# A gated spectral-attention block: the first pair of batches in f32, batch by batch, with another order of steps

## What was changed

Pair 0 no longer splits its attention operands: its matmuls take f32 operands (`transform32`, the f32 tables, which were loaded before as well). From its lags on it goes by batches of 64 rows: lags, top 8, softmax, transposed weights, spectrum, mix, residual, second norm and its transpose. Its gate and up take 64 tokens at a time and twice the column tiles, so each of four steps is one batch and about half the columns. All pairs: the two subtractions ahead of the exponentials come before `match_replace` (step `sub`), and exponentials and match run beside each other. One buffer of `xn_hi` and `xn_lo` is left in place of two. `ORDER` is a new order of all steps. The helper steps `warm`, `EXP_FROM_PSUM` and `NORM_ON_POOL` exist but are empty.

```diff
+BATCH_SPANS = ((0, 8), (8, 14), (0, 8), (8, 14))
+DOWN_SPANS = ((0, 4), (4, 8), (8, 11), (11, 14))
-stats1:0 rstd1:0 k_hi:0 k_lo:0 q_norm:0 stats1:1 q_hi:0 k_hi:1 q_lo:0 rstd1:1 kspec:0 k_lo:1 q_norm:1 qspec:0
+stats1:0 rstd1:0 q_norm:0 kspec:0 qspec:0 kcopy:0 stats1:1 kcopy:0.1 vspec:0 prod:0 rstd1:1 vcopy:0 prod:0.1
+lags:0 k_hi:1 q_norm:1 lags:0.1 vcopy:0.1 k_lo:1 max:0 gates:0 scales:0 sub:0 kspec:1 match:0 exp:0 k_hi:2
...
-ON_VECTOR = (("m_lo", 0, 1), ("m_lo", 0, 3), ("p_lo", 0, 1), ("q_lo", 0, 0), ("scale", 0, 0), ("scale", 0, 1),)
+ON_VECTOR = (("scale", 0, 0), ("scale", 0, 1),)
...
+                    if p == 0:
+                        pe.wait_ge(whole_first, 16)
+                        pe.wait_ge(ctx_loaded[0], 16)
                         last = transform32(banks, "even_kv", ctx_sb[:, p, :])
...
+                if step == "lags" and p == 0:
+                    pe.wait_ge(whole_loaded, 16)
+                    pe.wait_ge(prod_done, n + 1)
                     for c in range(CH):
+                        last = nc.tensor.matmul(psum[:, lag_bank(p, n), (2 * c + n) * L:(2 * c + n + 1) * L],
+                                                prod[:, e, n, c * P:(c + 1) * P],
+                                                consts32[:, WHOLE_LAG0:WHOLE_LAG0 + L], start=True, stop=True)
...
+                if step == "wspec" and p == 0:
+                    b, m = n // 2, n % 2
...
+                    nc.tensor.matmul(psum[:, w_bank(p, m, b), :], consts32[0:L, forward32(("even", "odd")[m])],
+                                     w_whole[:, b, :], start=True, stop=True).then_inc(w_spectra, 1)
...
+                if step == "mix" and p == 0:
+                    b, m = n // 2, n % 2
+                    pe.wait_ge(mixed_done, nth("mix_prod", p, 2 * m + b))
+                    last = nc.tensor.matmul(psum[rows(b), mix_bank(p, b), :], mix_matrix32(m), mixed[:, e, 2 * m + b, :],
+                                            start=m == 0, stop=m == 1)
...
+            def widen(w, bank, e, span, tok):
+                n = tok.stop - tok.start
...
+                            last = nc.tensor.matmul(psum[:, bank, a * n:(a + 1) * n], w[:, k, m * P:(m + 1) * P],
+                                                    xt[:, e, k, tok], start=(k == 0 and part == 0),
...
+                if step == "sub":
...
+                        nc.vector.tensor_tensor(lag_cols(expo, p, n), corr, top[:, :, 0:1].broadcast_to(corr.shape),
+                                                ALU.subtract)
```

More of the change, by code:

```diff
@@ L115 @@
[L115 to L124, removed]
@@ new lines @@
+mix_prod:0.2 w_hi:0.1 p_hi:1 prod:1.1 mix:0.1 q_norm:2 p_lo:1 p_hi:1.1 wspec:0.2 residual:0 q_hi:2 p_lo:1.1
+wspec:0.3 lags:1 mix_prod:0.1 rstd2:0 mix_prod:0.3 mix:0.2 k_lo:2 xn:0 max:1 xt:0 q_lo:2 mix:0.3 x_hi:0 k_hi:3
+x_lo:0 sub:1 gate:0 k_lo:3 match:1 exp:1 tanh:0 sum:1 kspec:2 up:0 residual:0.1 kcopy:2 scale:1 kcopy:2.1
+w_rows_hi:1 stats1:3 rstd2:0.1 vspec:2 w_t:1 silu:0 gate:0.1 w_rows_lo:1 vcopy:2 xn:0.1 vcopy:2.1 rstd1:3
+qspec:2 k_hi:4 xt:0.1 w_t:1.1 prod:2 tanh:0.1 up:0.1 k_lo:4 prod:2.1 p_hi:2 silu:0.1 x_hi:0.1 p_lo:2 p_hi:2.1
@@ new lines @@
+x_lo:0.1 hid:0 p_lo:2.1 wspec:1 hid:0.1 h_hi:0 mix_prod:1 h_lo:0 lags:2 mix_prod:1.1 m_hi:1 max:2 h_hi:0.1
+wspec:1.1 m_lo:1 m_hi:1.1 gate:0.2 mix_prod:1.2 m_lo:1.1 sub:2 m_hi:1.2 m_lo:1.2 match:2 up:0.2 exp:2 tanh:0.2
+h_lo:0.1 sum:2 kspec:3 mix_prod:1.3 scale:2 gate:0.3 silu:0.2 m_hi:1.3 hid:0.2 kcopy:3 m_lo:1.3 mix:1
+w_rows_hi:2 q_norm:3 mix:1.1 kcopy:3.1 w_t:2 w_rows_lo:2 mix:1.2 stats1:4 h_hi:0.2 vspec:3 residual:1 tanh:0.3
+h_lo:0.2 up:0.3 vcopy:3 vcopy:3.1 q_hi:3 silu:0.3 down:0 w_t:2.1 rstd2:1 rstd1:4 xn:1 down:0.1 hid:0.3 q_lo:3
@@ new lines @@
+x_rows_hi:1 q_norm:4 h_hi:0.3 x_t:1 h_lo:0.3 stats1:5 qspec:3 wspec:2 x_rows_lo:1 prod:3 down:0.2 prod:3.1
+p_hi:3 x_t:1.1 mix_prod:2 p_hi:3.1 p_lo:3 down:0.3 mix_prod:2.1 m_hi:2 p_lo:3.1 m_hi:2.1 wspec:2.1 out:0
+m_lo:2 lags:3 mix_prod:2.2 gate:1 m_hi:2.2 max:3 m_lo:2.1 mix_prod:2.3 rstd1:5 up:1 sub:3 m_hi:2.3 m_lo:2.2
+k_hi:5 match:3 exp:3 gate:1.1 m_lo:2.3 q_hi:4 sum:3 tanh:1 kspec:4 silu:1 scale:3 tanh:1.1 stats1:6 mix:2
+kcopy:4 mix:2.1 q_lo:4 kcopy:4.1 hid:1 mix:2.2 w_rows_hi:3 vspec:4 residual:2 w_t:3 w_rows_lo:3 up:1.1 vcopy:4
@@ new lines @@
+vcopy:4.1 silu:1.1 rstd1:6 h_hi:1 qspec:4 h_lo:1 hid:1.1 gate:1.2 w_t:3.1 prod:4 rstd2:2 q_norm:5 p_hi:4
+p_lo:4 prod:4.1 up:1.2 tanh:1.2 xn:2 p_hi:4.1 silu:1.2 x_rows_hi:2 p_lo:4.1 gate:1.3 hid:1.2 h_hi:1.1 x_t:2
+k_hi:6 k_lo:5 wspec:3 up:1.3 mix_prod:3 h_lo:1.1 mix_prod:3.1 m_hi:3 down:1 h_hi:1.2 tanh:1.3 h_lo:1.2 q_hi:5
+silu:1.3 lags:4 hid:1.3 m_hi:3.1 down:1.1 x_rows_lo:2 max:4 h_hi:1.3 h_lo:1.3 x_t:2.1 match:4 down:1.2 store:0
+q_lo:5 sub:4 m_lo:3 down:1.3 exp:4 m_lo:3.1 wspec:3.1 sum:4 kspec:5 mix_prod:3.2 gate:2 scale:4 out:1 m_hi:3.2
@@ new lines @@
+mix_prod:3.3 m_lo:3.2 up:2 tanh:2 m_hi:3.3 silu:2 w_rows_hi:4 m_lo:3.3 stats1:7 gate:2.1 kcopy:5 w_t:4 hid:2
+kcopy:5.1 w_rows_lo:4 vspec:5 tanh:2.1 k_lo:6 mix:3 silu:2.1 vcopy:5 mix:3.1 w_t:4.1 q_norm:6 vcopy:5.1
+mix:3.2 h_hi:2 qspec:5 residual:3 up:2.1 prod:5 rstd2:3 p_hi:5 gate:2.2 hid:2.1 p_lo:5 xn:3 h_hi:2.1 prod:5.1
+wspec:4 h_lo:2 tanh:2.2 p_hi:5.1 up:2.2 mix_prod:4 p_lo:5.1 silu:2.2 m_hi:4 x_rows_hi:3 gate:2.3 h_lo:2.1
+hid:2.2 x_t:3 lags:5 mix_prod:4.1 h_hi:2.2 m_lo:4 down:2 tanh:2.3 max:5 m_hi:4.1 x_rows_lo:3 silu:2.3 up:2.3
@@ new lines @@
+sub:5 h_lo:2.2 x_t:3.1 down:2.1 match:5 exp:5 m_lo:4.1 hid:2.3 wspec:4.1 sum:5 h_hi:2.3 kspec:6 h_lo:2.3
+mix_prod:4.2 down:2.2 scale:5 mix_prod:4.3 m_hi:4.2 kcopy:6 m_lo:4.2 m_hi:4.3 gate:3 kcopy:6.1 m_lo:4.3
+w_rows_hi:5 q_hi:6 down:2.3 w_t:5 w_rows_lo:5 vspec:6 out:2 q_lo:6 mix:4 vcopy:6 mix:4.1 vcopy:6.1 rstd1:7
+mix:4.2 w_t:5.1 tanh:3 up:3 residual:4 gate:3.1 silu:3 rstd2:4 q_norm:7 xn:4 qspec:6 tanh:3.1 hid:3 wspec:5
+x_rows_hi:4 silu:3.1 up:3.1 x_t:4 x_rows_lo:4 prod:6 prod:6.1 p_hi:6 mix_prod:5 h_hi:3 gate:3.2 p_lo:6
@@ new lines @@
+p_hi:6.1 mix_prod:5.1 x_t:4.1 k_hi:7 h_lo:3 hid:3.1 store:1 up:3.2 tanh:3.2 p_lo:6.1 h_hi:3.1 silu:3.2 store:2
+gate:3.3 h_lo:3.1 hid:3.2 lags:6 h_hi:3.2 k_lo:7 up:3.3 tanh:3.3 m_hi:5 silu:3.3 down:3 m_lo:5 hid:3.3 max:6
+h_hi:3.3 h_lo:3.2 gate:4 sub:6 h_lo:3.3 match:6 exp:6 down:3.1 m_hi:5.1 q_hi:7 sum:6 m_lo:5.1 down:3.2 scale:6
+q_lo:7 w_rows_hi:6 down:3.3 w_t:6 w_rows_lo:6 wspec:5.1 kspec:7 mix_prod:5.2 up:4 out:3 m_hi:5.2 tanh:4
+mix_prod:5.3 m_lo:5.2 w_t:6.1 kcopy:7 store:3 silu:4 gate:4.1 m_hi:5.3 hid:4 kcopy:7.1 m_lo:5.3 mix:5 tanh:4.1
@@ new lines @@
+mix:5.1 h_hi:4 mix:5.2 vspec:7 h_lo:4 residual:5 up:4.1 vcopy:7 vcopy:7.1 silu:4.1 qspec:7 wspec:6 prod:7
+gate:4.2 mix_prod:6 p_hi:7 mix_prod:6.1 p_lo:7 prod:7.1 up:4.2 tanh:4.2 rstd2:5 hid:4.1 p_hi:7.1 xn:5 m_hi:6
+p_lo:7.1 wspec:6.1 silu:4.2 x_rows_hi:5 gate:4.3 hid:4.2 h_hi:4.1 x_t:5 lags:7 h_lo:4.1 h_hi:4.2 up:4.3
+tanh:4.3 m_hi:6.1 silu:4.3 x_rows_lo:5 down:4 hid:4.3 max:7 h_hi:4.3 h_lo:4.2 x_t:5.1 down:4.1 sub:7 m_lo:6
+mix_prod:6.2 h_lo:4.3 match:7 m_hi:6.2 down:4.2 m_lo:6.1 exp:7 sum:7 m_lo:6.2 gate:5 mix_prod:6.3 scale:7
@@ new lines @@
+down:4.3 tanh:5 m_hi:6.3 up:5 out:4 w_rows_hi:7 m_lo:6.3 silu:5 w_t:7 store:4 w_rows_lo:7 mix:6 mix:6.1
+mix:6.2 gate:5.1 residual:6 w_t:7.1 up:5.1 hid:5 rstd2:6 h_hi:5 xn:6 tanh:5.1 h_lo:5 gate:5.2 silu:5.1
+x_rows_hi:6 hid:5.1 x_t:6 h_hi:5.1 up:5.2 tanh:5.2 h_lo:5.1 silu:5.2 x_rows_lo:6 gate:5.3 hid:5.2 h_hi:5.2
+wspec:7 x_t:6.1 tanh:5.3 h_lo:5.2 up:5.3 mix_prod:7 mix_prod:7.1 m_hi:7 down:5 silu:5.3 m_hi:7.1 hid:5.3
+wspec:7.1 down:5.1 mix_prod:7.2 mix_prod:7.3 m_hi:7.2 h_hi:5.3 gate:6 h_lo:5.3 m_lo:7 down:5.2 tanh:6 m_lo:7.1
@@ new lines @@
+m_hi:7.3 silu:6 m_lo:7.2 up:6 m_lo:7.3 down:5.3 hid:6 mix:7 h_hi:6 out:5 mix:7.1 mix:7.2 gate:6.1 residual:7
+up:6.1 rstd2:7 tanh:6.1 silu:6.1 h_lo:6 gate:6.2 hid:6.1 xn:7 h_hi:6.1 up:6.2 x_rows_hi:7 tanh:6.2 x_t:7
+x_rows_lo:7 store:5 silu:6.2 gate:6.3 h_lo:6.1 hid:6.2 up:6.3 tanh:6.3 h_hi:6.2 silu:6.3 x_t:7.1 down:6
+hid:6.3 h_lo:6.2 h_hi:6.3 h_lo:6.3 down:6.1 gate:7 down:6.2 tanh:7 silu:7 down:6.3 up:7 out:6 store:6 gate:7.1
+hid:7 up:7.1 tanh:7.1 h_hi:7 silu:7.1 h_lo:7 gate:7.2 hid:7.1 up:7.2 tanh:7.2 h_hi:7.1 silu:7.2 h_lo:7.1
@@ L166 @@
+gate:7.3 hid:7.2 up:7.3 h_hi:7.2 tanh:7.3 h_lo:7.2 down:7 silu:7.3 hid:7.3 h_hi:7.3 h_lo:7.3 down:7.1 down:7.2
+down:7.3 out:7 store:7
 """.split()
@@ L173, in steps_in_order, with on_pool @@
         yield step, int(pair), int(part or 0)
-ON_VECTOR = (("m_lo", 0, 1), ("m_lo", 0, 3), ("p_lo", 0, 1), ("q_lo", 0, 0), ("scale", 0, 0), ("scale", 0, 1),)
+ON_VECTOR = (("scale", 0, 0), ("scale", 0, 1),)
+EXP_FROM_PSUM = ()
+NORM_ON_POOL = ()
+WARM_UP = ()
 def on_vector(step, p, n):
     return (step, p, n) in ON_VECTOR
[L186 to L197, removed]
+def on_pool(norm, p):
+    return (norm, p) in NORM_ON_POOL
 def parts_of(p):
@@ L248, in build @@
     inv_total = sb("inv_total", [P, 2, CH, 2])
-    w_whole = sb("w_whole", [P, D])
-    w_hi_rows = sb("w_hi_rows", [P, 2 if BY_DMA else 1, D], f16)
```

(197 more changed lines are left out.)

392 lines of the change are left out of this document (141 added, 251 removed).

## The program it belongs to

```python
qf = jnp.fft.fft(q, axis=2); kf = jnp.fft.fft(k, axis=2)
corr = jnp.fft.ifft(qf * jnp.conj(kf), axis=2).real
w, idx = jax.lax.top_k(corr.transpose(0, 1, 3, 2), topk)   # topk = 8
w = jax.nn.softmax(w, axis=-1)
for i in range(topk):
    g = jnp.minimum(idx[:, :, None, :, i] + pos, L - 1)
    out = out + w[:, :, None, :, i] * jnp.take_along_axis(v, g, axis=2)
...
x = x + jnp.tanh(g_xattn[0]) * attention(_layernorm(x), ctx, ctx)
h = jax.nn.silu(xn @ W_gate.T) * (xn @ W_up.T)             # xn = _layernorm(x), 1792 wide
x = x + jnp.tanh(g_ffn[0]) * (h @ W_down.T)
```

## Baseline

| | before |
|---|---|
| median of 3 runs | 234.69 us (233.81 to 235.1) |
| the profiled execution, its own time | 235.26 us |
| its span | 233.4 us |
| TensorE matmuls busy | 208.3 us (89%) |
| VectorE busy | 149.0 us (64%) |
| GpSimd busy | 139.9 us (60%) |
| ACT busy | 102.6 us (44%) |
| DMA read, written | 10.49 MB, 2.10 MB |

### Its profile

How to read it: one execution, slowest core, us unless ns; L and a number is a source line. 1 busy time by engine, 2 the same in 40 slices (tenths; PEclk the granted TensorE clock), 3 DMA queues, 4 the chain that set the end, 5 groups by cost and what they waited for, 6 DMA issues and landing times.

```text
span 233.4 us, 6265 instructions
## 1 busy us (share of the span) xinstructions
PE 208.3 (89%) x2552; PEld 144.6 (62%) x2552; DVE 149.0 (64%) x423; ACT 102.6 (44%) x197; POOL 139.9 (60%) x150
## 2 busy tenths in 40 slices
PE   0381676899999999999999999999999999999994
PEld 0130311687757785778657876777669657967961
DVE  1589887896986778769834768475838535423321
ACT  3375274449447462646464443444232530421420
POOL 1627366977897696668984596539645681530150
PEclk9998556799999999999999999999999999999999
DMA  5899922001120411020404020113002400301001
GB/s 171 282 447 430 382 90 45 0 4 25 22 49 0 94 25 22 3 45 3 94 0 94 14 34 3 22 25 93 1 1 47 93 0 3 91 2 47 4 0 45
DMA packets 19883, 16.64 MB, mean 71 GB/s; under 512 B 15888, under 2 KB 16272, under 8 KB 19472
## 3 DMA queue, kind: packets, MB, share of 16 engines
q1 hardware_dynamic: 19856, 16.26, 23.0%
HBM read 10.49 MB, written 2.10 MB: 54 GB/s over the span
## 4 chain that ended last, share of the span: by engine, by line
PE 86%; DVE 4%; DMA 2%; POOL 2%; ACT 2%; SPq 1%; issue 1%
PE psum L773 44%; PE psum L937 21%; PE psum L757 13%; PE psum L897 5%; DMA consts<-table 2%; POOL prod_lo L473 2%; PE psum L836 1%; DVE probs L653 1%; PE psum L838 1%; PE psum L837 1%; SPq L400 1%; DVE prod L631 1%; ACT prod_hi L539 1%; ACT mixed_hi L577 1%; ACT kv_spec L527 0%
## 5 line engine op out<-in xcount | busy, mean ns | idle before, releaser
L773 PE MATMUL psum<-xt_hi,wg 128*128 128x128 f16 x448 | 53.7, 220 | 0.0
L773 PE MATMUL psum<-xt_lo,wg 128*128 128x128 f16 x448 | 53.6, 219 | 0.0
L773 PE MATMUL psum<-xt_hi,wu 128*128 128x128 f16 x448 | 53.6, 219 | 0.0
L773 PE MATMUL psum<-xt_lo,wu 128*128 128x128 f16 x448 | 53.5, 219 | 0.0
L501 POOL TENSOR_TENSOR hid_lo<-hid,hid_hi 128x512 f16<-128x512 f32 (+1 forms) x32 | 33.5, 1049 | 26.6 <-ACT hid_hi L594 26.6
L773 PEld LDWEIGHTS psum<-xt_hi,wu 128*128 128x128 f16 x448 | 43.6, 98 | 4.5 <-issue 3.8
L773 PEld LDWEIGHTS psum<-xt_hi,wg 128*128 128x128 f16 x448 | 43.7, 98 | 4.0 <-issue 3.4
L773 PEld LDWEIGHTS psum<-xt_lo,wu 128*128 128x128 f16 x448 | 43.8, 98 | 0.7
L773 PEld LDWEIGHTS psum<-xt_lo,wg 128*128 128x128 f16 x448 | 43.9, 98 | 0.6
L937 PE MATMUL psum<-wd,hid_hi 128*128 128x512 f16 x112 | 42.5, 379 | 0.0
L937 PE MATMUL psum<-wd,hid_lo 128*128 128x512 f16 x112 | 42.4, 379 | 0.0
(11 more groups left out here) (75 smaller groups left out, 335.3 us busy)
## 6 DMA issues: line engine op xcount, KB each, us to landing
out<-x_sb SPq DMA_DIRECT2D x8, 256.0 KB, 2.3
wg<-w_gate SPq DMA_DIRECT2D x1, 1792.0 KB, 11.0
wu<-w_up SPq DMA_DIRECT2D x1, 1792.0 KB, 14.8
wd<-w_down SPq DMA_DIRECT2D x1, 1792.0 KB, 18.7
ctx_sb<-ctx SPq DMA_DIRECT2D x1, 1024.0 KB, 20.7
x_sb<-x SPq DMA_DIRECT2D x1, 1024.0 KB, 22.7
x_sb<-x SPq DMA_DIRECT2D x2, 256.0 KB, 4.0
ctx_sb<-ctx SPq DMA_DIRECT2D x2, 256.0 KB, 4.4
```

Of the source, the lines that this page charges most:

```text
L773: last = nc.tensor.matmul(psum[:, bank, a * P:(a + 1) * P], w[:, k, m * P:(m + 1) * P], xt[:, e, k, :], start=(k == 0 and part == 0), stop ...
```

## Expected

TensorE was taken as the bound from the first gate on, pair 0's chain before it. 234.7 us less 12 for the earlier gate plus 2 given back made 224.7; predicted 224.5 us, range 218.5 to 230.5.

## Timing with the edit

Run time went down by 3.3%.

The changed kernel took 227.03 us (median of 4 runs, 226.23 to 227.56) against 234.89 us before (the median of 4 runs; the table above has 3): 7.9 us less, a ratio of 0.9665 with a 95% interval of 0.9615 to 0.9715. The forecast was 224.5 us in a range of 218.5 to 230.5. The profiled execution took 226.23 us, with a span of 224.3 us.

A forecast was written before the change was run, and what follows sets the result against it.

The forecast's parts named there:

- bound by TensorE behind the first gate, and by pair 0's chain ahead of it: Whole kernel before: TensorE busy without a gap from 45.16 to 216 us; ahead of that, pair 0's chain through all engines.
- 3.8 us of idle time: End of the kernel before: TensorE idle for about 3.8 us behind its dense work, which ends at 216 us.
- the splits and the wait for the f16 table: Pair 0's chain: both go; TensorE starts at 9.37 us for that table, the f32 table should be there at about 6.
- The 2.60 us of two low halves: Chain ahead of the first gate: counted among the splits that go, beside 1.24 us for two high halves.
- the batch-wise order: Pair 0: lets the first batch's feed-forward part begin before the second batch is through; no size of its own.
- the first gate would come at 33 us: Start of pair 0's feed-forward part: first gate 12 us earlier than 45.16 us.
- An f32 matmul of 512 columns was put at 1 to 2 us: Chain to the first gate: estimated time each with the clock low, about ten of them on it.
- VectorE's 21 us of steps: New order ahead of the first gate: some 21 us of VectorE steps from about 4 us, with waits.
- 2 us would be given back: First stretch after the gate: VectorE 17.11 and GpSimd 16.47 of 20.84 us busy, pair 1 still splits; costs 2 us.
- a net 10 us: Whole kernel: what is kept of the 12 us earlier first gate after 2 us are given back.

## Looking back

### Why the prediction came out as it did

The main cause of the 7.9 us is where the new order puts the feed-forward steps of the first batch: while the second batch, and pairs 1 and 2, are still in VectorE. These are eight steps: gate, tanh, up and silu, each in two parts. The batch-wise attention lets them start early. With them moved behind the second batch, all else as changed, the kernel took 233.35 us, so 6.3 of the 7.9 us went. They work in two ways. They keep TensorE at its 2.4 GHz level: with them moved the granted clock was 0.50 from 30 to 42 us, and with the clock held there by matmuls that nobody reads 3.6 us came back (229.74 us). And they hand ScalarE and VectorE their feed-forward work early: with them moved and the clock held, VectorE waited 3.2 us for two late tanh steps, and 2.7 us stayed lost.

In the kernel before, two f16 matmuls of 512 columns on the two row halves start 0.42 us behind the two before them at 10.62 us, soon after TensorE's first work, and 0.22 us at 16.79 us, after the matmuls between. The Trainium skill, "TensorE: Matmul & The Clock Gate", Part 1, says that "the default state is throttled, and activity releases the throttle". The trace agrees with that.

Point by point:

- *That the kernel is bound by TensorE behind the first gate, and by pair 0's chain ahead of it.* This held in the main. Behind the gate it is nearly true: in the changed kernel TensorE misses 2.45 us in the first 21 us after it and none from 50 to 206 us. At the end the forecast read 3.8 us of idle time, but 0.6 of them lie behind the end of the span; it is 3.2 us in both kernels. With 2.1 us of TensorE's work added ahead of the gate 1.1 us were swallowed by a wait for VectorE, and with 2.1 us of VectorE's work added at 30 us the time rose by 2.5 us; there the two engines take turns.
- *That the splits and the wait for the f16 table on pair 0's chain are what goes.* They go, but this is the small part: f32 operands alone, in the old order, took the time down by 1.6 us at most (ratio 0.9933; by the medians it rose by 0.5 us). The old order still put the lags of pair 1, whose operands are split by GpSimd, ahead of pair 0's weights, and TensorE stood there for 5.04 us. The 2.60 us of two low halves at 20.98 us, which the forecast counted as a split that goes, are this very split of pair 1: the lags of pair 0 had started by 17.10 us, and those of pair 1 wait for it until 23.71 us. The changed kernel still makes it (2.49 us at 21.25 us), and only the order takes it off the chain. The forecast named the batch-wise order but gave it no term of its own.
- *That the first gate would come at 33 us.* It came at 28.54 us. An f32 matmul of 512 columns was put at 1 to 2 us with the clock low. The first two, side by side on the two row halves, took 1.83 us (5.53 to 7.36 us). At the high level one took 0.93 us (two of one batch's way back in 1.86 us), and the granted clock stayed at 1.00 up to the gate. The forecast had VectorE's 21 us of steps start at about 4 us, which leaves some 8 us for waits. VectorE was busy 20.5 us of the 25.0 us from its first statistics (3.54 us) to the gate, so the steps were sized well and the waits came to 4.5 us.
- *That 2 us would be given back, as pair 1 must be ready in time and VectorE and GpSimd are nearly full.* This is the step that failed: 7.5 us were. From the first gate to the end the span held 188.2 us before (233.4 - 45.16) and 195.8 us after (224.3 - 28.54). The rows give about 7.4 us of the difference. The three spectra of pair 2 (0.82, 0.75 and 0.77 us), its lags (0.86) and half of pair 1's weights' spectrum (0.76) were done ahead of the old first gate and now lie behind the new one: 4.0 us, and with the transposes of pair 0's second batch (0.34) 4.3 us. Waits of TensorE make 2.45 us; they come near the 2 us that the forecast gave back. Gate and up in 64 columns make 0.6 us: 64 such matmuls took 1.88 us where 32 of 128 columns took 1.79, and pair 0 has seven such groups. The first and largest of these was not in the forecast's sum at all: an earlier start is worth only what is not pushed behind it.

The two errors, 4.5 us too little gained at the gate and 5.5 us too little given back, nearly cancel, and that is luck: the forecast of a net 10 us lies near the 9.1 us by which the two profiled spans differ, though neither term was right. The medians differ by 7.9 us, as the profiled execution lay 0.4 us above its kernel's median before and 0.8 us below it after.

What stays open: whether the batch-wise order would do as well with f16 splits was not tried, so f32 may be needed for the early gate even though it earns little by itself. Nor were the smaller parts tried by themselves, such as the subtractions ahead of the match in all pairs and the new order of the later pairs; with the f32 operands they share the 1.6 us that were left when the eight steps were moved.

### What to carry to other kernels

When a start-up chain is made shorter, count the work that was done while the chain was waiting: what slips behind the new start is paid later, and only the rest is gain. Ready matmuls that later steps need can pay twice when they are laid into such a chain: here they kept TensorE's clock up (3.6 us) and fed the engines behind it early (2.7 us). The order brought more here than taking steps out of the chain did. A part of a change is best tried in the old order too: f32 alone looked like the main thing and brought 1.6 us at most.

### What the runs showed of the hardware

The granted clock that the profile gives is not the rate in the first microseconds: in the kernel before it reads 1.00 from 6 to 12 us, while the matmuls there run at half the pace that they have at 16 us. Two f16 matmuls of 512 columns on the two row halves start 0.42 us behind the two before them at first, and 0.22 us later:

```profile
6.00:12.00 6.00, 2.63 (x14) 0.96 (x16) 2.94 (x5) 2.34 (x4) 3.39 (x4) 1.00 0.90 295
```

```profile
10.20 0.63 PE L757 MATMUL psum<-k_hi,consts 64*128 64x512 f16 x2
10.62 0.63 PE L757 MATMUL psum<-q_hi,consts 64*128 64x512 f16 x2
...
16.57 0.38 PE L757 MATMUL psum<-k_lo,consts 64*128 64x512 f16 x2
16.79 0.38 PE L757 MATMUL psum<-k_hi,consts 64*128 64x512 f16 x2
```

An f32 matmul of 512 columns took 0.93 us at the high level, against about 0.22 us for an f16 pair on two row halves. The Trainium skill, "FP8 and Floating Point Precision", TensorE Precision Notes, counts four passes for true FP32; the ratio here, about 4.2, agrees.

The second norm of the first batch took VectorE 2.40 us at 24.69 us, on the chain to the first gate. Beside it GpSimd ran two subtractions from 24.55 to 26.80 us, and the step ended 0.3 us behind them:

```profile
24.55 1.15 POOL L504 TENSOR_TENSOR k_lo<-ctx_sb,k_hi 128x512 f16<-128x512 f32 x1
25.66 1.14 POOL L508 TENSOR_TENSOR q_lo<-normed,q_hi 128x512 f16<-128x512 f32 x1
```

The same step of the second batch took 0.68 us at 35.91 us, beside a GpSimd subtraction that ran from 35.14 to 36.31 us. With the first batch's eight feed-forward steps moved it began 0.1 us behind the start of that subtraction and took 1.37 us; each time it ended 0.3 us behind the subtraction:

```profile
36.11 1.37 DVE L765 TENSOR_SCALAR xn<-x_sb,mean_var,rstd 64x512 f32<-64x512 f32 x1
```

```profile
36.03 1.16 POOL L519 TENSOR_TENSOR w_lo_rows<-probs,w_hi_rows 128x512 f16<-128x512 f32 x1
```

In the kernel before, where no GpSimd step was running when it began, the same norm of a whole pair took 0.54 us at 40.91 us.

The Trainium skill, "SBUF — State Buffer", section "SBUF: two separate sides", calls the port pair that the two engines share an exclusive lock, held for a whole instruction. These rows fit that, though the first of them outlasted two GpSimd steps and not one; no run here took GpSimd's steps away to show it.
